# Graph layer with mixture of experts: the gate units of a top-2 router are interleaved in another order

**Trace summary.** How to read it: one execution, slowest core, us unless ns; L and a number is a source line. 1 busy time by engine, 2 the same in 40 slices (tenths; PEclk the granted TensorE clock), 3 DMA queues, 4 the chain that set the end, 5 groups by cost and what they waited for, 6 DMA issues and landing times.

```text
span 2428.7 us, 43360 instructions
## 1 busy us (share of the span) xinstructions
PE 1942.5 (80%) x12034; PEld 1291.4 (53%) x12035; DVE 1523.5 (63%) x3810; ACT 1105.7 (46%) x3117; POOL 1408.7 (58%) x1315
## 2 busy tenths in 40 slices
PE   4657777798889888899999899988774999999930
PEld 2435553455555555444444444434664888888830
DVE  5999998888888888454545455543554333333348
ACT  3736552333333333455555555543551444444433
POOL 1174434477777777477777777773574555433333
PEclk9669888899999998999999999999557999999975
DMA  8411002233332323233333434368664555555574
GB/s 284 133 45 31 28 26 29 59 97 92 89 88 87 92 86 91 67 111 112 112 113 111 111 112 121 112 88 80 228 228 113 93 95 95 94 94 94 94 213 148
DMA packets 163353, 254.66 MB, mean 105 GB/s; under 512 B 27025, under 2 KB 123667, under 8 KB 163188
## 3 DMA queue, kind: packets, MB, share of 16 engines
q0 software_dynamic: 66864, 150.75, 27.2%
q1 hardware_dynamic: 93364, 99.37, 13.4%
q10 hardware_dynamic: 2960, 2.57, 0.3%
HBM read 188.61 MB, written 63.98 MB: 104 GB/s over the span
## 4 chain that ended last, share of the span: by engine, by line
PE 34%; POOL 9%; DMA 5%; issue 5%; DVE 5%; ACT 1%; DVEq 0%; SPq 0%; POOLq 0%; ACTq 0%
PE bqk L2071 9%; PE bank L2051 8%; PE b L1811 6%; POOL big L775 6%; DMA big<-xn_dram,big 5%; POOL z_dram L784 3%; PE bank L1928 3%; PE bqk L1939 2%; PE b L1823 2%; PE b L2041 1%; DVE big L1598 1%; DVE st L1136 1%; DVE acc L1380 1%; DVE big L1590 1%; PE bank L2011 0%
## 5 line engine op out<-in xcount | busy, mean ns | idle before, releaser
L775 POOL DMA_INDIRECT big<-xn_dram,big x880 | 898.7, 1021 | 348.6 <-issue 227.1
L1811 PE MATMUL b<-big 128*128 128x256 f32 x1760 | 499.7, 410 | 72.7 <-DMA big<-xn_dram,big 64.7
L1811 PEld LDWEIGHTS b<-big 128*128 128x128 f32 x1760 | 325.0, 200 | 289.8 <-DVE acc L1372 131.4
L804 POOL DMA_INDIRECT sum_dram<-mid,idxy x113 | 175.3, 1551 | 275.6 <-ACT mid L1043 218.0
L1372 DVE TENSOR_TENSOR acc<-acc,b 128x256 f32 x440 | 183.0, 416 | 219.3 <-PE b L1811 209.8
L915 ACT ACTIVATE big<-big 128x128 f32<-128x128 f32 x880 | 279.4, 403 | 16.5 <-DVE big L1350 15.9
L2071 PE MATMUL bqk<-big,mid 128*128 x896 | 220.9, 389 | 28.7 <-issue 27.2
L2051 PEld LDWEIGHTS bank<-late,mid 128*128 128x128 f32 x1808 | 221.2, 193 | 5.7
L2051 PE MATMUL bank<-late,mid 128*128 128x128 f32 x1808 | 221.7, 276 | 0.0
L1361 DVE SCALAR_TENSOR_TENSOR big<-big 128x512 f32<-128x512 f32 x220 | 151.7, 689 | 107.4 <-ACT big L915 107.1
L969 ACT ACTIVATE big<-bank 128x512 f32<-128x512 f32 (+1 forms) x208 | 102.3, 578 | 249.2 <-PE bank L1928 249.2
(11 more groups left out here) (330 smaller groups left out, 3439.1 us busy)
## 6 DMA issues: line engine op xcount, KB each, us to landing
big<-w SPq DMA_DIRECT2D x32, 512.0 KB
mid<-z_dram SPq DMA_DIRECT2D x114, 130.0 KB, 2.1
mid<-b SPq DMA_DIRECT2D x113, 128.0 KB, 3.3
big<-xn_dram,big POOLq DMA_INDIRECT x880
sum_dram<-mid SPq DMA_DIRECT2D x19, 640.0 KB, 12.0
big<-sum_dram SPq DMA_DIRECT2D x18, 640.0 KB, 8.6
acc<-x_pad SPq DMA_DIRECT2D x10, 640.0 KB, 6.7
xn_dram<-big SPq DMA_DIRECT2D x9, 640.0 KB, 3.2
```

The costliest lines, as they stand in the source:

```text
L775: pool.indirect_dma_start(out=gx[t % GB], out_offset=None, in_=xn_dram, in_offset=bass.IndirectOffsetOnAxis(ap=dstA[:, t:t + 1], axis=0)). ...
L804: pool.indirect_dma_start(out=sum_dram[t % 2], in_=yo[t % 4], in_offset=None, out_offset=bass.IndirectOffsetOnAxis(ap=idxy[t % 4][:, 0:1], ...
L1811: a = pe.matmul(ps_pair[p % 2][:, 0:C], wd[t % (2 * EB)], gx[t % GB], start=(j == 0), stop=(j == 1))
```

**Old kernel.**

| | us |
|---|---|
| median of 3 runs (lowest, highest) | 2433.59 (2430.46, 2436.51) |
| the profiled execution, its own time | 2430.47 |
| its span | 2428.7 |
| PE busy | 1942.5 (80%) |
| DVE busy | 1523.5 (63%) |
| POOL busy | 1408.7 (58%) |
| ACT busy | 1105.7 (46%) |
| gate stage, first statistics to last scatter | 1699.3 to 1846.2 |
| granted PE clock from 1710 to 1832 | 0.50 |
| share of the chain that ended last: z_dram scatters, L784 | 3% |

**Task.**

```python
xn = layernorm(x)                                   # x: 6250 nodes x 256
x = x + segment_sum(edge_weight * xn[src], dst) + mix(xn)   # edges and attention, earlier stages
z = layernorm(x)
# the layer's expert block on z:
gate_logits = z @ gate_w + gate_b                   # 16 experts
topk_vals, topk_idx = top_k(gate_logits, 2)
topk_w = softmax(topk_vals)
h = relu(z @ w1[e] + b1[e]);  expert_out = h @ w2[e] + b2[e]
y = z + sum(topk_w * expert_out[topk_idx])
x = x + layernorm(y) * gamma + beta
```

**Change tried.** On PE, `rank(u-1)` no longer stands ahead of `logits(u)` but inside it, behind the transposes of tiles 0 to 3 and the logits of tiles 0 and 1. On ACT, `gate_z(u)` and the root of unit u+1 stand ahead of the copies of unit u, and `gate_exp(u-1)` stands behind `gate_z(u)`, the root and the first two copies. On DVE, statistics run two units ahead and the scales of unit u+1 stand ahead of `gate_back(u)` instead of in its middle.

```diff
-            def gate_turn(u):
-                for j in range(unit_tiles(u)):
+            def gate_turn(u, first, end):
+                for j in range(first, min(end, unit_tiles(u))):
...
+            gate_root(0)
             for u in range(NU):
-                gate_root(u)
+                gate_z(u)
+                if u < NU - 1:
+                    gate_root(u + 1)
+                gate_turn(u, 0, 2)
                 if u:
                     gate_exp(u - 1)
-                gate_z(u)
-                gate_turn(u)
+                gate_turn(u, 2, U)
             gate_exp(NU - 1)
...
# gate_back
-                if u < NU - 1:
-                    scales(u + 1, s_grt, s_gsc)
...
# VectorE
             gate_front(0)
             scales(0, s_grt, s_gsc)
+            gate_front(1)
             for u in range(NU):
                 if u < NU - 1:
-                    gate_front(u + 1)
+                    scales(u + 1, s_grt, s_gsc)
+                if u < NU - 2:
+                    gate_front(u + 2)
                 gate_back(u)
...
# TensorE, in logits(u, between)
                 turn(0)
                 for j in range(n):
                     if j < n - 1:
                         turn(j + 1)
+                    if j == 2 and between is not None:
+                        rank(between)
                     pe.wait_ge(s_zT, u * U + j + 1)
...
-            logits(0, 0)
-            for u in range(NU):
-                rank(u)
-                if u < NU - 1:
-                    logits(u + 1, (u + 1) % 2)
+            logits(0)
+            for u in range(1, NU):
+                logits(u, u - 1)
+            rank(NU - 1)
```

More of the change, by code:

```diff
@@ L1992, in _ @@
             proj(NK - 1)
[L1995 to L2013, removed]
             def rank(u):
@@ L2028, in rank, with logits, turn @@
                 a.then_inc(s_rk, 1)
-            logits(0, 0)
-            for u in range(NU):
-                rank(u)
-                if u < NU - 1:
-                    logits(u + 1, (u + 1) % 2)
+            def logits(u, between=None):
+                n = unit_tiles(u)
+                k = u % 2
+                def turn(j):
+                    g = (U * k + j) % 2
+                    pe.wait_ge(s_z, u * U + j + 1)
+                    for c in range(2):
+                        a = pe.transpose(ps_zT[g][:, c * P:(c + 1) * P], zt5[u % 3][:, j, c * P:(c + 1) * P], ident[:])
+                    a.then_inc(s_zTp, 1)
+                turn(0)
+                for j in range(n):
+                    if j < n - 1:
+                        turn(j + 1)
+                    if j == 2 and between is not None:
+                        rank(between)
+                    pe.wait_ge(s_zT, u * U + j + 1)
+                    for c in range(2):
+                        a = pe.matmul(ps_lg[k][:, j * X:(j + 1) * X], zT[(U * k + j) % 2][:, c, :], gw[:, c, :],
+                                      start=(c == 0), stop=(c == 1))
+                a.then_inc(s_lg, 1)
+            logits(0)
+            for u in range(1, NU):
+                logits(u, u - 1)
+            rank(NU - 1)
             pe.wait_ge(s_cc, NU + 1)
```

**After the run.** The kernel needs nearly the same time, 0.21% more.

The changed kernel takes 2438.46 us (median of 29 runs, 2433.52 to 2442.20) against 2433.48 us (median of 30 runs) for the kernel before: ratio 1.0021, 95% interval 1.0015 to 1.0026. It is slower by 5.0 us, or 0.21%.

The account below looks back on a forecast made before the run. The prediction took GpSimd, issuing the scatters, as the limit. It added 20 us of stalls for late tables and 6 us of later start, 26 us in all, giving 2459 us with a range of 2446 to 2469.

Parts of the forecast that it names:

- GpSimd limits the stage: Between about 1700 and 1846 us GpSimd bounds the kernel; shortening the work of TensorE, VectorE or ScalarE wins nothing.
- Stalls of GpSimd for late tables: Units 0 to 8: tables behind the next unit's scaling cost about 2.6 us per unit, 20 us in all.
- the way from the scaling that waits for it to the next scatter: From the start of gate_z(u) to the scatter using the table of unit u-1: some 12.5 us.
- the landing time: Wait from the last scatter of unit u-3 to the scaling of unit u, taken as 5.4 us.
- four such pairs of units: Units 0 to 8 taken two at a time, each pair 30.7 us instead of 25.5, giving 20 us.
- The later start: First scatter of the gate stage: its table comes near 1723.5 us instead of 1717.8, 5.7 us later.
- Two terms of 1.3 us for table loads ahead of the roots: Table loads counted with the roots on ScalarE, each load and root together put at 1.6 us.
- The strongest way to the other side: Scatters land sooner, TensorE speeds up, tables of units 1 to 8 stay ahead: about 2437 us; chance within 0.3% 0.06.

**Why the prediction was right in side and wrong in size.**

**GpSimd limits the stage, so nothing was to be won.** Right. 98 scatters of rows, each 0.97 us with 0.30 us before it, make 12.75 us for a unit of ten, while the other engines' loop took 11.8 us. The change would have had to start the first scatter earlier. With a fourth buffer for the normalised rows, which takes every stall away and leaves the new order, the loop is 11.6 us and the kernel takes 1.0003 (0.9993 to 1.0013) of the time before.

**The main cause of the 5.0 us.** The index table of unit u-1 now waits for work of unit u: its rank (the prefix sums on TensorE) stands behind the scaling of unit u (ScalarE writing its normalised rows) and two tiles of its logits, and its exponential behind the scaling, a root and two copies. This starts the first scatter 1.7 us later, and because the scaling of unit u also waits until the scatters of unit u-3 have landed, GpSimd then waits 4.4 us for tables in units 2 to 7. Putting rank and exponential back ahead of unit u, with all else of the change kept, gave 1.0000 (0.9991 to 1.0009) and a stage as long as before (146.2 against 145.95 us; 151.94 with the change). Without the wait for landed scatters, by the fourth buffer, the 4.4 us were gone. The two parts sum to 6.1 us in the profiled execution; the time says 5.0 us, with an interval from 3.7 to 6.3.

**Stalls of GpSimd for late tables, predicted at 20 us, measured at 4.4.** The mechanism was right: two units now take ten scatters, the landing of the last, and the way from the scaling that waits for it to the next scatter. That way was put at 12.5 us and measured 12.1. The step that failed was the landing time. The prediction took 5.4 us after the end of the last issue, which is 6.3 us after its start, from one scaling of the kernel before, and kept it. It measured 2.6 to 4.5 us after the start. It is no constant: it hangs on how long before the last scatters the batch of one store and two weight loads, which follows each scaling on the SyncE queue, was issued. Before, the batch was issued 3.6 us ahead of the last scatter of a unit (1752.2 against 1755.8); in the changed kernel it is issued 7.8 us ahead (1753.9 against 1761.7), because the scaling itself has moved. Scatters issued just behind the batch landed in 6.5 us, the one 7.8 us behind it in 2.5. So the change cured part of the wait that it put on the path. Holding the batch back on its queue, to 1.0 to 5.8 us ahead of the last scatter, brought 5.2 to 6.8 us from that scatter to the scaling, 13.7 us of stalls and 9.5 us more time.

The sum of the prediction over four such pairs of units gives 20.6 us, 16.2 too much. The landings on this path (2.7, 2.6, 4.3 and 3.2 us instead of 6.3) are 12.6 us of it, the way from scaling to scatter 2.4, and 1.2 is counted twice, since 12.75 us for ten scatters already holds the 0.30 us behind the last of them. Two landings in the changed kernel took over 4 us. For one the last scatter stood only 5.9 us behind the batch; for the other it stood 8.0 us behind it, like its neighbours with 2.6 us, and why it took 4.5 stays open.

**The later start, predicted at 6 us, measured at 1.7.** Two terms of 1.3 us for table loads ahead of the roots were counted that did not occur. In the trace of the changed kernel the root of unit 1 follows the scalings of unit 0 at once, and the exponential of unit 0 is the first to load a table:

```profile
1705.91 2.57 ACT L1007 ACTIVATE mid<-acc,nbias,rstd 128x256 f32<-128x256 f32 x5 [0.46 <-DVE nbias L1531]
...
1708.39 0.28 ACT L996 ACTIVATE std<-mv,eps 128x5 f32<-128x5 f32 x1
...
1715.65 0.29 ACT L996 ACTIVATE std<-mv,eps 128x5 f32<-128x5 f32 x1
...
1716.49 1.28 ACT L1013 ACT_TABLE_LOAD   x1
```

The kernel before already showed it: there too the root of unit 1 ran straight behind scalings and copies, and the load came with the exponential.

```profile
1709.52 0.29 ACT L996 ACTIVATE std<-mv,eps 128x5 f32<-128x5 f32 x1
1709.83 1.28 ACT L1013 ACT_TABLE_LOAD   x1
```

Root, scaling and copy run on here without a load between them; only the change between root and exponential, in either direction, costs 1.28 us. The Trainium skill, "ScalarE: Activation LUTs", section "Table sets: the hidden batching unit", says that copy and identity are in every set; the trace agrees, with no load between 1705.91 and 1716.49 us. The Trainium skill, "ScalarE: Activation LUTs", section "What ACT_TABLE_LOAD costs", puts a load at about 1.28 us and a drain with it at about 1.38; the trace agrees on the load, 1.28 us, but no drain shows: in the changed kernel a scaling ends at 1725.91, its load starts at 1725.92 and the root at 1727.22 us.

The 4.0 us too much fall into three parts. The scaling of unit 1 was put at 1711.4 us, 12.1 us after the first statistics, and came after 10.45: 1.7 us, of which one load is 1.3. From there to the table 11.6 us were counted and 9.8 measured: 1.8 us, of which the other load is 1.3. And the prediction's own terms, 1711.4 and 11.6, give 1723.0 and not the 1723.5 that it states: 0.5 us.

**The strongest way to the other side** was that scatters land sooner and TensorE speeds up, so that the tables stay ahead and only part of the late start remains, about 2437 us, with a chance of 0.06. The time came out close to that, 2438.5 us, but only part of this came about. The landings were some 3 us shorter, while TensorE's granted clock stayed at 0.50, its 1.2 GHz level, the tables of six units were still late by 4.4 us in all, and all of a start that came 1.7 us later remained. That the number is near is in part luck. The prediction named shorter landings as a way, but its sum treated the landing time as given.

**What to carry to other kernels.**

Before overlapping two units of work, find the engine that has no gaps; here it was the one that issues the scatters, and the other engines' loop was already shorter than its round. An instruction that is moved behind work of the next unit also takes over all that this work waits for, above all a buffer that comes free when a transfer lands. And a landing time read from a trace belongs to the traffic at that moment: when the change moves the instruction that triggers a batch of transfers, place the batch anew on the timeline before using the number.

**What the runs showed of the hardware.**

Scatters of 128 rows issued by GpSimd landed 2.4 to 6.8 us after their start in one stage of the changed kernel (2.4 to 6.7 before), the long ones behind one store of 640 KB and two loads of 512 KB: 6.5 us for a scatter 0.2 us behind their first issue, 2.5 us for one 7.8 us behind it. The Trainium skill, "DMA: Bandwidth & Descriptors", section "Anatomy of one DMA — SWDGE (gpsimd) path", gives a fixed cost of about 2.0 us and bytes over the bandwidth; by it a scatter of 130 KB would land in an estimated 2.3 us. The shortest landings agree (2.4 us), the others show what the formula leaves out, the other transfers under way.

When GpSimd had been idle for a table, its scatter started 0.8 to 0.9 us after the end of the conversion that wrote the table (1762.59 to 1763.41 us, and 1717.80 to 1718.69 us for the first scatter before), while a table ready in time cost nothing beyond the usual 0.30 us. In these traces a table thus had to be ready nearly a microsecond before its scatter was due.

TensorE's granted clock was 0.50, its 1.2 GHz level, from 1710 to 1832 us before and after the change, with TensorE busy 84.7 of these 122 us before and 86.7 after; the new order did not bring the higher level.
